# One input queue, an earlier norm of image 0 and more dummy products in a deformable-attention and soft-MoE kernel

**Profiler page.** One profiled execution on the slowest core, in us unless ns is written; L12 is line 12 of the kernel. 1 busy time (PEld: TensorE's weight loads), 2 busy tenths in 40 slices (PEclk: granted clock), 3 DMA queues, 4 the chain that ended last, 5 costly groups with the idle time before them and its releaser, 6 DMA issues.

```text
span 201.4 us, 2978 instructions; the slowest of 8 cores (199.5 to 201.4 us)
## 1 busy us (share of the span) xinstructions
PE 186.7 (93%) x1096; PEld 149.8 (74%) x1096; DVE 99.7 (49%) x204; ACT 94.9 (47%) x188; POOL 70.1 (35%) x72
## 2 busy tenths in 40 slices
PE   7269699999999999899999998999999999999994
PEld 5035445646458768798898887899899988889994
DVE  0246873467753996666334459359540332211261
ACT  2045896766713897522237155778410333122230
POOL 2112339947600004727355031031550543345500
PEclk9999999999999999999999999999999999999999
DMA  5997000000043000000000000000000000000001
GB/s 61 239 294 262 2 0 5 2 0 0 3 101 107 0 0 3 2 0 0 3 0 2 2 3 0 0 0 3 0 26 29 0 0 0 3 0 0 0 3 52
DMA packets 4350, 6.08 MB, mean 30 GB/s; under 512 B 496, under 2 KB 3696, under 8 KB 4336
## 3 DMA queue, kind: packets, MB, share of 16 engines
q1 hardware_dynamic: 3904, 5.68, 9.6%
q10 hardware_dynamic: 432, 0.22, 1.1%
HBM read 5.37 MB, written 0.52 MB: 29 GB/s over the span
## 4 chain that ended last, share of the span: by engine, by line
PE 83%; DVE 6%; DMA 4%; ACT 3%; issue 2%; POOL 0%; SPq 0%; DVEq 0%; ACTq 0%
PE bank L1223 59%; PE bank L1344 7%; DMA xs<-x 4%; PE bank L1355 2%; PE bank L1442 2%; PE bank L1451 2%; PE bank L1432 1%; PE bank L1333 1%; PE bank L1249 1%; PE bank L1389 1%; DVE col_max L667 1%; PE bank L1504 1%; PE bank L1286 1%; ACT dispT L1010 1%; PE bank L1364 1%
## 5 line engine op out<-in xcount | busy, mean ns | idle before, releaser
L335 POOL TENSOR_TENSOR hidden_lo<-h_f,hidden_hi 128x512 fp32r<-128x512 f32 x32 | 41.4, 1294 | 86.8 <-DVE hidden_hi L722 86.8
L1049 ACT ACTIVATE h_f<-bank,col_rec 128x512 f32<-128x512 f32 x32 | 21.8, 689 | 53.0 <-PE bank L1223 51.4
L722 DVE CAST hidden_hi<-h_f 128x512 fp32r<-128x512 f32 x32 | 21.5, 673 | 49.1 <-ACT h_f L1049 49.1
L1223 PE MATMUL bank<-comb_hi,hidden_hi 128*128 128x256 f32 x128 | 36.9, 288 | 0.7 <-issue 0.7
L1223 PE MATMUL bank<-comb_lo,hidden_hi 128*128 128x256 f32 x128 | 36.2, 283 | 0.0
L1223 PE MATMUL bank<-comb_hi,hidden_lo 128*128 128x256 f32 x128 | 36.1, 282 | 0.0
L1223 PE MATMUL bank<-z_hi,disp_hi 128*128 128x512 f32 x64 | 25.8, 403 | 0.4 <-issue 0.4
L1223 PEld LDWEIGHTS bank<-comb_hi,hidden_hi 128*128 128x128 f32 x128 | 24.4, 191 | 1.1 <-POOL hidden_lo L335 0.9
L1223 PE MATMUL bank<-z_lo,disp_hi 128*128 128x512 f32 x64 | 25.2, 393 | 0.0
L1223 PE MATMUL bank<-z_hi,disp_lo 128*128 128x512 f32 x64 | 25.1, 393 | 0.0
L1223 PEld LDWEIGHTS bank<-comb_hi,hidden_lo 128*128 128x128 f32 x128 | 24.4, 191 | 0.2
(11 more groups left out here) (166 smaller groups left out, 342.6 us busy)
## 6 DMA issues: line engine op xcount, KB each, us to landing
w_in<-w SPq DMA_DIRECT2D x2, 1024.0 KB, 10.0
logits<-slot_embeds SPq DMA_DIRECT2D x1, 1024.0 KB, 12.9
small_operands<-small SPq DMA_DIRECT2D x1, 539.5 KB, 9.9
small_operands<-small SPq DMA_DIRECT2D x1, 521.5 KB, 11.7
xs<-x SPq DMA_DIRECT2D x2, 256.0 KB, 7.6
out<-xs SPq DMA_DIRECT2D x4, 128.0 KB, 1.7
small_operands<-small SPq DMA_DIRECT2D x1, 385.0 KB, 11.9
small_operands<-small ACTq DMA_DIRECT2D x1, 212.5 KB, 6.2
```

Source lines behind the costliest of these rows:

```text
L335: pool.tensor_tensor(lo, h_f[:, i % 2], hi.bitcast(F32), ALU.subtract).then_inc(g.h_lo_ready, 1)
L722: dve.tensor_copy(h_p[s % 2][0][:, fh * BANK:(fh + 1) * BANK], h_f[:, i % 2]).then_inc(g.h_hi_ready, 1)
L1049: act.activation(h_f[:, i % 2], ring_bank("up", p, i)[:], ACT.Gelu, scale=col_rec[:, p, i // 2:i // 2 + 1])\
L1223: last = pe.matmul(ps, stationary[u], moving[v], start=first and i == 0 and j == 0, stop=final and i == len(steps) - 1 and j == len(TERMS) ...
```

**Starting point.**

- time, median of 3 runs: 203.17 us (202.74 to 203.21)
- time of the profiled execution: 203.29 us
- its span, slowest core (core 3): 201.4 us
- spans of the other cores: 199.5 to 201.0 us
- TensorE busy with products, core 3: 186.7 us (93%)
- VectorE, ScalarE, GpSimd busy: 99.7, 94.9, 70.1 us
- chain that ended last, by engine: TensorE 83%, VectorE 6%, DMA 4%, ScalarE 3%
- first operands (212.5 KB), issue to landing: 6.2 us
- one image (256 KB), issue to landing: 7.6 us, median of two

**Reference program.**

```
t  = layernorm over channels of x                     # x: 16 images, 256 channels, 16x16
xn = t * ln_g + ln_b, cut into four 8x8 windows per image
q  = per-group projection of xn (8 groups of 16)
offsets = tanh(gelu(depthwise conv 6x6, stride 4 of q + off_b1) @ off_w2) * 4
kv = bilinear samples of xn at the 2x2 grid + offsets; k, v = projections of kv
bias = MLP(2 -> 64 -> 64 -> 1) of sign(pos) * log1p(|pos|), pos = query grid - sample positions
x  = x + out_w @ (softmax(q k / 4 + bias) v) + out_b
y  = layernorm(x), as 256 tokens of 256 values per image
logits = rms_norm(y) @ rms_norm(slot_embeds).T        # 1024 slots
slots  = softmax over tokens (logits).T @ rms_norm(y)
out    = x + softmax over slots (logits) @ (gelu(slots @ w1) @ w2)
```

**Modification.** All inputs are issued on SyncE's queue, the first operands (212.5 KB) between the two images and the two columns (one value for each partition) behind the operands for the bias. VectorE's list has the norm of image 0 ahead of the statistics of image 1. TensorE's list has queries and tokens of image 0 ahead of the transposes of image 1, and 20 dummy products here instead of 14 (11 at the start, then 2, 2, 2 and 3).

```diff
--- before.py
+++ after.py
@@ -288,8 +288,12 @@
             @block.sync
             def _(sp):
                 sp.dma_start(xs[:, 0:TILES], x[0].rearrange("t p d -> p t d")).then_inc(g.x_loaded, 16)
+                sp.dma_start(cols[:, 0:FOR_QUERIES], small[:, 0:FOR_QUERIES]).then_inc(g.early, 16)
                 sp.dma_start(xs[:, TILES:TT], x[1].rearrange("t p d -> p t d")).then_inc(g.x1_loaded, 16)
                 sp.dma_start(cols[:, FOR_QUERIES:FOR_BIAS], small[:, FOR_QUERIES:FOR_BIAS]).then_inc(g.for_bias, 16)
+                for column, name in ((b2_col, "cpb_b2"), (w3_col, "cpb_w3")):
+                    lo, hi = COLS[name]
+                    sp.dma_start(column[:], small[0:1, lo:hi].rearrange("o p -> p o")).then_inc(g.columns_got, 16)
                 sp.dma_start(cols[:, FOR_BIAS:FOR_SAMPLES], small[:, FOR_BIAS:FOR_SAMPLES]).then_inc(g.for_samples, 16)
                 sp.dma_start(se_n, slot_embeds.rearrange("(e p) d -> p e d", p=P)).then_inc(g.se_got, 16)
                 sp.dma_start(cols[:, FOR_SAMPLES:LOADED], small[:, FOR_SAMPLES:LOADED]).then_inc(g.late, 16)
@@ -451,10 +455,16 @@
 
                     statistics(0)
                     variance(0)
+                    normed(0)
                     statistics(1)
-                    normed(0)
                     variance(1)
-                    normed(1)
+
+                def norm_second():
+
+                    dve.wait_ge(g.rstd_ready, IMAGES)
+                    for t in range(TILES, TT):
+                        dve.tensor_scalar(xn_tok[:, t], xs[:, t], mv[:, t, 0:1], rstd[:, t:t + 1],
+                                          ALU.subtract, ALU.mult).then_inc(g.xn_ready, 1)
 
                 def offset_conv(m):
 
@@ -746,6 +756,7 @@
                                              se_p[0][part].bitcast(F32), ALU.mult, ALU.subtract).then_inc(g.se_lo_done, 1)
 
                 norm()
+                norm_second()
                 offset_conv(0)
                 offset_conv(1)
                 key_positions()
@@ -1079,10 +1090,6 @@
                     copy(se_p[0][:, d, half * BANK:(half + 1) * BANK], ring_bank("seT", 0, n)[:],
                          scale=col("gamma_slot")[:, d:d + 1]).then_inc(g.se_hi_done, 1)
 
-                act.dma_start(cols[:, 0:FOR_QUERIES], small[:, 0:FOR_QUERIES]).then_inc(g.early, 16)
-                for column, name in ((b2_col, "cpb_b2"), (w3_col, "cpb_w3")):
-                    lo, hi = COLS[name]
-                    act.dma_start(column[:], small[0:1, lo:hi].rearrange("o p -> p o")).then_inc(g.columns_got, 16)
                 load_table(ACT.Gelu, 0)
                 normed(0)
                 normed(1)
@@ -1506,15 +1513,18 @@
 
                 every_piece = range(FF_TILES)
                 pe.wait_ge(g.blank_done, 1)
-                keep_clock(10)
+                keep_clock(11)
                 pe.wait_ge(g.early, 16)
                 normed_channels(0)
-                normed_channels(1)
+                keep_clock(2)
                 queries(0)
                 tokens(0)
+                keep_clock(2)
+                normed_channels(1)
+                keep_clock(2)
                 queries(1)
                 tokens(1)
-                keep_clock(4)
+                keep_clock(3)
                 offsets()
                 keep_clock(2)
                 sampling_offsets()
```

**After the run.** New time over old: 0.9862, so faster.

The changed kernel takes 200.25 us (median of 4 runs, 199.78 to 200.95) against 203.19 us for the kernel before (202.74 to 203.31): ratio 0.9862, 95% interval 0.9829 to 0.9895, a gain of 2.9 us. The profiled execution took 199.78 us, with a span of 198.0 us on its slowest core, core 2.

The account below looks back on a forecast made before the run. The prediction took two input transfers and TensorE's list of short products to bound the kernel's start. Gains of 0.7 us (low clock) and 2.7 us (high) weighted 0.67 and 0.33 gave 1.4 us, so 201.8 us, range 200.0 to 203.2.

Parts of the forecast that it names:

- the arrival of image 0: Kernel start: with the first operands no longer moving beside it, image 0 lands about 1 us earlier, near 6.3 us.
- Image 1 was allowed to come 0.5 us later: Kernel start: even if image 1 lands 0.5 us later, it is normed before its transposes start near 13.8 us.
- the gain 0.7 us at the lower clock: Start of TensorE's list: at 1.2 GHz durations image 1's queries end at 16.4 us against 17.1, a gain of 0.7.
- this list can eat the gain: TensorE ahead of image 1's transposes: most of the 2.3 us won is spent on image 0's queries, tokens and dummies.
- one chance in three to stay at 2.4 GHz: TensorE's clock at the start, slowest core: chance one in three that it stays high, weighting 2.7 us by 0.33.
- this idle time at 2.3 us: TensorE ahead of its first transposes: the idle gap on core 3 shrinks from 4.9 us to about 2.3 us.
- the case that the clock stays high: TensorE's start at 2.4 GHz: each piece halves and the gain is near 2.7 us; chance one in three.
- time won ahead of the first bias product stays won: Behind the kernel's start TensorE is busy almost throughout, so time won before the first bias layer should stay won.
- The strongest way to a slower kernel: Input transfers: one queue drains more slowly, image 1 lands near 12 us, its queries end near 17.9; kernel 204.0 us.

**Why the prediction was right in direction and wrong in size.**

The measured outcome is a gain of 2.9 us (203.19 to 200.25), and its main cause is that all inputs moved on one queue: image 0 reached the cores at 3.8 us instead of 7.1 and image 1 at 7.5 instead of 8.5 (medians of the cores). With the queues put back and everything else kept, the kernel took 204.41 us, 1.2 us more than before; the single queue alone gave 201.63. The new orders of VectorE and TensorE turn the early image 0 into another 1.4 us (201.63 to 200.25), and the change hangs on them too: with VectorE's order put back the kernel took 203.53 us, with TensorE's order put back 201.41. What the orders do is in large part to leave TensorE no long idle time in which its clock falls: where one of them was put back, the cores that kept 2.4 GHz reached the first bias product at 19.0 to 20.2 us and the others at 21.1 to 23.0. The extra dummy products give nothing that can be measured in the time (200.44 us without them).

- The forecast was 201.8 us, faster, as the likeliest time: the direction was right, the gain of 1.4 us was half of the measured one, and the time lies near the lower end of the range, 200.0 to 203.2 us.
- The step that failed is the arrival of image 0. It was put 1 us earlier, near 6.3 us; it came at 3.6 to 4.3, more than 3 us earlier. The forecast gave the 212.5 KB of first operands that moved beside image 0 a price of about 1 us, without a working; that is near what they take by their size (0.8 us at the 263 GB/s of the kernel before, core 3, 6 to 9 us). With the operands and the two columns back on the second queue, image 0 came at 6.7 to 7.5 us again; with only the two columns there it came at 3.7 to 4.7. So the operands have to be there for the large delay; that they would bring it without the columns is not shown. In the kernel before, operands and image landed nearly together (0.72 + 6.2 = 6.9 us and 7.26 us on core 3).
- Image 1 was allowed to come 0.5 us later, as it became third on its queue. It came 1.0 us earlier (8.54 to 7.54). With only the two columns (256 pieces of 4 bytes) on the second queue it came at 8.70, so it was moving these that brought it forward (whether by their new queue or their later place isn't told apart).
- From these two terms the sum went wrong: image 0's early arrival took its own list out of the way and shortened TensorE's idle time, and image 1's arrival then set the end. The forecast had TensorE start on image 0 at 8.7 us and come to image 1 at 13.8, late for it, and called the gain 0.7 us at the lower clock. Measured on the slowest core: start at 6.17, and at 10.92 TensorE had waited 1.27 us for image 1's norm. There image 0's queries, tokens and dummies in TensorE's list, which were to eat the gain by standing ahead of image 1, ran in time that would have been idle; on the other cores the wait was 0.6 us or less, and on four of them none. The queries of image 1 ended at 13.44 us, against a forecast of 16.4 and 17.12 before.
- That this list can eat the gain was right, and it is worse than forecast: with the inputs on two queues and all else as changed, image 1 was normed from 12.11 us on and was transposed from 15.04 on, about 1 us of it behind two dummies, and the kernel was slower than before (204.41 us). With one queue and VectorE's old order the list ate the gain too (203.53 us).
- The clock was given one chance in three to stay at 2.4 GHz. On the slowest core, and on all eight, the granted clock was 1.00 from 6 to 16 us. The reason given, a shorter idle time ahead of the first transposes, fits the rows: 4.9 us idle before, under 0.8 now. The forecast had this idle time at 2.3 us, as it had image 0 late, and with an idle time of that length the low clock was indeed the likelier: with VectorE's old order kept, the clock fell on the six cores whose idle time was 2.2 us or more, and not on the two with 1.2 and 1.4 us. No single length of idle time divides the cores in all runs: with TensorE's old order it fell after 1.9, 2.4 and 2.7 us and stayed after 1.7 to 2.3. In the Trainium skill, "TensorE: Matmul & The Clock Gate", Part 1, the gate between 1.2 and 2.4 GHz is set by how busy TensorE has recently been; the traces agree. The dummies between the pieces were not needed to keep it high: without them seven of eight cores stayed at 1.00 there.
- The 2.7 us named for the case that the clock stays high lie near the measured 2.9, but that is luck. They leave out that TensorE would then have waited for image 1: with image 1 at 10.3 us, as forecast, and the 2.46 us that the changed kernel needs from its statistics to its transposes, these could not begin before 12.8. The 2.52 us from there to the end of its queries give 15.3, a gain of 1.8. The other 1.9 us, which make up the 3.7 us by which the queries ended earlier, are image 1, there at 8.46 us on the slowest core instead of 10.3. (The two profiled executions are 3.5 us apart in time, the medians 2.9.)
- The step that time won ahead of the first bias product stays won was right: from there to the end all eight kernels needed 177.8 to 178.4 us on their slowest cores.
- The strongest way to a slower kernel, a single queue that drains more slowly so that image 1 lands near 12 us, did not happen: image 1 was there at 6.9 to 8.5 us. The 17.9 us put down for the end of its queries had no working; by the forecast's own steps (1.96 us to rstd, 0.5 to the transposes, then 1.1, 1.0 and 0.5) it would have been 17.1, no later than before. In the Trainium skill, "DMA: Bandwidth & Descriptors", section "Issuing engines are not separate DMA queues", transfers of all issuing engines run on the same 16 DMA engines and interleave. The traces agree: by 4 us both queues together had moved 0.20 to 0.41 MB on the cores of the kernel before, and the single queue 0.41 to 0.47 MB on those of the changed kernel. The two columns did land earlier when they had the second queue to themselves (the first at 3.6 us instead of 8.8), and nothing used them before 15.3 us.

Why image 0 loses more than 3 us with 212.5 KB and the columns beside it is open in part. Its data itself was late: by 4 us SyncE's queue had moved 0.12 to 0.23 MB on the cores of the kernel before, less than image 0's 256 KB, and 0.41 to 0.47 MB on those of the changed kernel. But by 5 us it had moved 0.28 to 0.35 MB on six of the eight cores of the kernel before, and VectorE was released to image 0 only at 6.5 to 7.5 us there. Whether single pieces of the image or only the report of its landing were missing in that time isn't shown.

**What to carry to other kernels.**

Put what the first stage needs at the front of one queue, in the order of need, and transfers in tiny pieces behind it: a second queue did not add speed, it put less urgent bytes beside the urgent ones. An order of work that puts image 0's whole chain ahead of image 1's paid 1.4 us where image 0 came 3.8 us earlier than image 1, so that the chain nearly fitted in the wait; the same order with its dummies (about 1 us of it) cost 1.2 us where the two queues let them come some 1.5 us apart. So forecast arrivals and list order together, and never price one with the other's old times.

**What the runs showed of the hardware.**

- With 256 pieces of 4 bytes, 1 KB in all, moving beside 212.5 KB of operands, the operands took 6.4 us from issue to landing instead of 4.8 (medians of the eight cores; 6.5 and 4.6 us on the slowest).
- The granted clock can also fall later, between the offsets and the bias MLP, where TensorE has short products and waits: in the changed kernel on cores 1, 3 and 7 it fell between 16.4 and 17.3 us. From ScalarE's gelu to the first bias product these cores need 5.97, 5.31 and 5.97 us, where core 2, at 1.00 throughout, needs 5.07. With the first part now short, this is one of the differences between cores that is left.
- Core 3 of the kernel before shows a granted clock of 1.00 for the whole execution, yet its products of image 0 last 1.09 to 1.12 us as on core 0, which shows 0.50. Here the duration of a known product is the safer sign: the four transposes of an image last 0.60 to 0.76 us where the clock is at 2.4 GHz and 1.09 to 1.12 us where it is at 1.2.
